# Weighing a quarter of the expert tiles on ScalarE instead of GpSimd

### What does this kernel compute?

```python
x = x + attention(layernorm(x))
h = layernorm(x)
probs = softmax(h @ gate_w.T + gate_b)             # 8 true and 2 null experts
combine_w = normalised weights of the top 2        # tokens x 8, zero where not chosen
expert_out = einsum('td,edh->teh', h, expert_w) + expert_b
x = x + einsum('te,teh->th', combine_w, expert_out)
```

### What does the change do?

For the expert tiles that ScalarE takes, the single copy of 128x512 becomes four activations of 128x128, each with its expert's weight per token as the scale, after a wait for the gate. GpSimd's multiply of these tiles is left out, with the wait behind it, and the count of its steps goes from 5 to 4.

```diff
-MIX_STEPS = 5
+MIX_STEPS = 4
...
                 e_taken(pool, f"e{t}a", b)
                 e_taken(pool, f"e{t}b", b)
-                pool.wait_ge(gate, GATE_STEPS * (b + 1))
-                if (f"e{t}b", b) in a_at:
-                    raw = slice(4 if (f"e{t}a", b) in d_at else 0, NE)
-                    four = [P, raw.stop - raw.start, P]
-                    pool.tensor_tensor(prod[:, t % 2, raw, :], prod[:, t % 2, raw, :],
-                                       combine_w[:, b % 2, t, raw].unsqueeze(2).to_broadcast(four),
-                                       ALU.mult).then_inc(mixed, 1)
-                    pool.wait_ge(mixed, n + 1)
-                    steps = 1
-                else:
-                    steps = 2
                 pool.tensor_tensor(sum4[:, :, :], prod[:, t % 2, 0:4, :], prod[:, t % 2, 4:8, :], ALU.add)\
-                    .then_inc(mixed, steps)
+                    .then_inc(mixed, 1)
...
                 else:
-                    take(b, name, prod_of(act, b, name).rearrange("p e d -> p (e d)"), bank[:, :])
+                    t, half = e_of(name)
+                    weighed = prod_of(act, b, name)
+                    a_made(act, name, b)
+                    act.wait_ge(gate, GATE_STEPS * (b + 1))
+                    for e in range(4):
+                        last = act.activation(weighed[:, e, :], bank[:, P * e:P * e + P], ACT.Identity,
+                                              scale=combine_w[:, b % 2, t, 4 * half + e:4 * half + e + 1])
+                    last.then_inc(a_done, 1)
```

More of the change, by code:

```diff
@@ L477, in mix @@
                 e_taken(pool, f"e{t}b", b)
-                pool.wait_ge(gate, GATE_STEPS * (b + 1))
-                if (f"e{t}b", b) in a_at:
-                    raw = slice(4 if (f"e{t}a", b) in d_at else 0, NE)
-                    four = [P, raw.stop - raw.start, P]
-                    pool.tensor_tensor(prod[:, t % 2, raw, :], prod[:, t % 2, raw, :],
-                                       combine_w[:, b % 2, t, raw].unsqueeze(2).to_broadcast(four),
-                                       ALU.mult).then_inc(mixed, 1)
-                    pool.wait_ge(mixed, n + 1)
-                    steps = 1
-                else:
-                    steps = 2
                 pool.tensor_tensor(sum4[:, :, :], prod[:, t % 2, 0:4, :], prod[:, t % 2, 4:8, :], ALU.add)\
-                    .then_inc(mixed, steps)
+                    .then_inc(mixed, 1)
+                pool.wait_ge(mixed, n + 1)
+                pool.tensor_tensor(sum2[:, :, :], sum4[:, 0:2, :], sum4[:, 2:4, :], ALU.add).then_inc(mixed, 1)
                 pool.wait_ge(mixed, n + 2)
-                pool.tensor_tensor(sum2[:, :, :], sum4[:, 0:2, :], sum4[:, 2:4, :], ALU.add).then_inc(mixed, 1)
+                pool.tensor_tensor(sum1[:, :], sum2[:, 0, :], sum2[:, 1, :], ALU.add).then_inc(mixed, 1)
                 pool.wait_ge(mixed, n + 3)
-                pool.tensor_tensor(sum1[:, :], sum2[:, 0, :], sum2[:, 1, :], ALU.add).then_inc(mixed, 1)
-                pool.wait_ge(mixed, n + 4)
                 if t == 0:
```

### What did one profiled run look like?

How to read it: one execution, slowest core, us unless ns; L and a number is a source line. 1 busy time by engine, 2 the same in 40 slices (tenths; PEclk the granted TensorE clock), 3 DMA queues, 4 the chain that set the end, 5 groups by cost and what they waited for, 6 DMA issues and landing times.

```text
span 486.9 us, 8624 instructions
## 1 busy us (share of the span) xinstructions
PE 457.1 (94%) x2884; PEld 152.6 (31%) x2886; DVE 428.5 (88%) x922; ACT 330.9 (68%) x635; POOL 268.7 (55%) x412
## 2 busy tenths in 40 slices
PE   6899999999999999999999999999999999999895
PEld 5433222432223322332223322332223322322241
DVE  6799899989899899989999899989998999975257
ACT  2126898786786768687786768687786777777410
POOL 7849371345355665748755665748753346152554
PEclk9999999998999999999999999999999999999999
DMA  7302100210021001200021001200021000000001
GB/s 260 131 24 84 35 3 13 94 35 3 1 86 54 1 3 63 93 8 1 24 88 51 2 2 62 96 6 3 23 81 58 3 3 24 3 1 26 0 1 43
DMA packets 19499, 19.40 MB, mean 40 GB/s; under 512 B 3832, under 2 KB 17022, under 8 KB 19455
## 3 DMA queue, kind: packets, MB, share of 16 engines
q1 hardware_dynamic: 18654, 18.19, 11.2%
q10 hardware_dynamic: 800, 0.66, 0.4%
HBM read 3.23 MB, written 2.10 MB: 11 GB/s over the span
## 4 chain that ended last, share of the span: by engine, by line
PE 59%; DVE 30%; ACT 5%; issue 3%; POOL 1%; DMA 0%; POOLq 0%; DVEq 0%; ACTq 0%
DVE neg_max L679 21%; PE pv_bank L909 18%; PE a_bank L877 12%; PE d_bank L988 7%; PE d_bank L891 5%; PE a_bank L988 3%; ACT probs L613 3%; PE a_bank L955 3%; PE d_bank L984 2%; PE d_bank L975 1%; ACT xn_t L576 1%; PE d_bank L959 1%; PE d_bank L965 1%; PE d_bank L929 1%; DVE ctx_tok L699 1%
## 5 line engine op out<-in xcount | busy, mean ns | idle before, releaser
L679 DVE TENSOR_REDUCE neg_max<-d_bank 128x1 f32<-128x512 f32 x512 | 324.0, 680 | 21.2 <-PE d_bank L891 19.8
L613 ACT ACTIVATE probs<-a_bank 128x512 f32<-128x512 f32 x512 | 274.2, 595 | 69.9 <-PE a_bank L877 68.7
L891 PE MATMUL d_bank<-k_rows,q_rows 64*128 64x512 bf16 x512 | 163.6, 384 | 5.6 <-DVE neg_max L679 3.4
L877 PE MATMUL a_bank<-q_rows,k_rows 64*128 64x512 bf16 x512 | 158.1, 383 | 9.9 <-ACT probs L613 3.2
L909 PE MATMUL pv_bank<-probs,v_ones 128*32 128x512 f32 x1024 | 137.3, 608 | 0.8 <-ACT probs L613 0.7
L877 PEld LDWEIGHTS a_bank<-q_rows,k_rows 64*128 64x128 bf16 x512 | 36.5, 94 | 158.1 <-ACT probs L613 109.9
L454 POOL TENSOR_TENSOR max_parts<-neg_max,zeros 128x16 bf16<-128x16 f32 x32 | 7.0, 220 | 95.6 <-DVE neg_max L679 95.5
L489 POOL TENSOR_TENSOR sum<-prod 128x512 f32<-128x512 f32 x29 | 36.8, 1271 | 22.2 <-DVE prod L717 19.8
L891 PEld LDWEIGHTS d_bank<-k_rows,q_rows 64*128 64x128 bf16 x512 | 37.4, 93 | 28.7 <-DVE neg_max L679 24.6
L988 PE MATMUL d_bank<-w_exp,xn_t 128*128 128x512 f32 x78 | 43.0, 639 | 0.0
L717 DVE TENSOR_TENSOR prod<-d_bank,combine_w 128x512 f32<-128x512 f32 x35 | 23.9, 685 | 15.1 <-PE d_bank L988 14.7
(11 more groups left out here) (123 smaller groups left out, 487.0 us busy)
## 6 DMA issues: line engine op xcount, KB each, us to landing
q_rows<-qk_parts SPq DMA_DIRECT2D x96, 64.0 KB, 2.1
k_rows<-qk_parts SPq DMA_DIRECT2D x86, 64.0 KB, 2.1
x_all<-x SPq DMA_DIRECT2D x8, 256.0 KB, 6.2
layer_out<-y SPq DMA_DIRECT2D x8, 256.0 KB, 2.0
k_rows<-qk_parts ACTq DMA_DIRECT2D x10, 64.0 KB, 2.2
w_exp<-experts SPq DMA_DIRECT2D x1, 512.0 KB
q_rows<-max_rows SPq DMA_DIRECT2D x32, 16.0 KB
q_rows<-zero_rows SPq DMA_DIRECT2D x6, 64.0 KB
```

What stands on the lines that cost most here:

```text
L613: act.activation(probs[:, a % NPROBS, :], a_tile("st", a)[:, :], ACT.Exp).then_inc(a_done, 1)
L679: V.reduce_max(neg_max[:, n % 2, t, c:c + 1], d_tile("s", u)[:, :], AX_X, negate=True)\
L877: T_.matmul(a_tile("st", a)[:, :], k_rows[b % 2][strip, pair, keys], q_rows[b % 2][strip, pair, :], start=True, stop=True).then_inc(a_fill ...
L891: T_.matmul(d_tile("s", u)[:, :], q_rows[b % 2][strip, pair, queries], k_rows[b % 2][strip, pair, :], start=True, stop=True).then_inc(d_fi ...
```

### How long did it take before?

| what | value |
|---|---|
| time, median of 3 runs | 488.47 us (488.18 to 488.79) |
| the profiled execution: its own time | 488.75 us |
| the profiled execution: its span | 486.9 us |
| PE busy | 457.1 us, 94% |
| DVE busy | 428.5 us, 88% |
| ACT busy | 330.9 us, 68% |
| POOL busy | 268.7 us, 55% |
| chain that ended last | PE 59%, DVE 30%, ACT 5%, issue 3%, POOL 1% |

### What was predicted before the run?

TensorE was taken to bound the kernel (94% busy, 59% of the chain). Stalls behind e0b and e1b of 5.9 us, less at most 0.1 us at the end, gave 494.0 us, 8 times in 10 between 490.2 and 497.5 us.

### What happened to the run time?

Slower: a run takes 0.88% more time than it did.

The kernel got slower. The changed kernel takes 492.81 us (median of 4 runs, 492.07 to 493.5) against 488.49 us of the kernel before in the same runs: a ratio of 1.0088, 95% interval 1.0071 to 1.0106, or about 4.3 us. The profiled execution took 492.8 us and has a span of 491.0 us, 4.1 us longer than that of before. TensorE's granted clock does not explain this: it was 1.00 (the upper of its two levels, 2.4 GHz) from 140 to 440 us in both traces, where most of the loss falls. It dipped earlier, to 0.83 between 20 and 40 us in the changed kernel and to 0.95 and 0.97 in the two stretches of 20 us from 100 us on in the kernel before. What this and all else leaves ahead of the first weighed tile is small: that tile starts at 127.12 us against 126.86 us, and these 0.26 us are not the change's.

The account below looks back on a forecast made before the run.

Parts of the forecast that it names:

- Four activations take 0.7 us longer than the copy: On ScalarE, four activations of 128 columns with a per-partition operand take about 1.3 us, 0.7 us more than the copy.
- Behind e0b all of this reaches TensorE, behind e1b most of it: At TensorE's transpose of the maxima: six e0b tiles at about 0.6 us, five e1b at about 0.45 us, 5.9 us.
- Nothing is lost behind the other weighed tiles, e2b and e3b: Behind e2b and e3b TensorE has more work before their bank comes round again; nothing was counted.
- GpSimd's multiplies are worth almost nothing before the end: GpSimd holds 1% of the chain, so the multiplies it loses are worth almost nothing before the end.
- The end gains at most 0.1 us, because VectorE's last sum does not come earlier: At the end GpSimd's shorter chain saves at most 0.1 us: VectorE's last sum ends at 484.38 us, GpSimd's at 484.50 us.
- The case for the other side: VectorE's ring of four banks absorbs the stalls, GpSimd's freed time brings tail and split maxima forward: about 487.3 us.

### Why was the prediction right, and where its terms were off?

The main cause is that TensorE waits for a PSUM bank. ScalarE held the bank of a weighed tile 1.14 us where the copy held it 0.585 us, and behind two tiles of each sequence (e0b and e1b) TensorE wants that very bank two slots later for the transpose of the row maxima. TensorE's waits for ScalarE's weighed tile at this transpose went from 1.0 to 5.9 us in all. With only these two groups of tiles weighed by ScalarE the kernel took 493.62 us against 488.53 us, more than all of the loss; with only the other two groups 487.86 us. With the order of two tasks turned round, so that TensorE has 1.05 us of other work before it needs the bank, the change took 487.22 us against 487.52 us without it: the same ScalarE work, no loss, and no such wait left.

- *Four activations take 0.7 us longer than the copy.* Right in kind, mis-sized: 0.55 us. The first activation of 128 columns takes 0.37 us (0.40 was estimated) and each further one adds (1.14 - 0.37) / 3 = 0.26 us (0.30 was estimated). The Trainium skill's page ScalarE: Activation LUTs, section What ACT_TABLE_LOAD costs, gives 186 ns and 0.833 ns a column, 93 ns more for a per-partition operand, and 93 ns of overlap between neighbours. An estimate by it is 0.39 us for one and 1.26 us for four, so the measurements lie 5 and 10% below.
- *Behind e0b all of this reaches TensorE, behind e1b most of it.* Right: the distance between the starts of the tiles e0b and e1b grew by 0.52 us and that from e1b to the next weighed tile, e2b, by 0.32 us, where 0.6 and 0.45 us were forecast. The forecast counted six tiles e0b and five tiles e1b, 5.9 us. Five of each make 5 x (0.52 + 0.32) = 4.2 us, and from the sixth e0b to the end the kernel took 0.28 us longer (88.45 against 88.17 us).
- *Nothing is lost behind the other weighed tiles, e2b and e3b.* Nearly right: 0.09 us a sequence behind e2b, 0.5 us in all.
- *GpSimd's multiplies are worth almost nothing before the end.* Wrong. Taken away alone, with ScalarE's copy left as it was (the weights of these tiles are then left out), the kernel took 487.53 us against 488.53 us (ratio 0.9971, 0.9957 to 0.9985). GpSimd held only 1% of the chain but was in VectorE's way: small VectorE steps of the gate with two inputs in SBUF took 0.18 us where GpSimd was idle and up to 0.77 us where it was at an addition, and ended just behind it. An earlier GpSimd spares VectorE some of that, 0.21 us a sequence.
- *The end gains at most 0.1 us, because VectorE's last sum does not come earlier.* Right: from the last copy of the normalised tokens (`xn2_t`) to the end it is 491.0 - 475.49 = 15.51 us, against 486.9 - 471.38 = 15.52 us before.

The sum as measured: 4.2 + 0.5 - 5 x 0.21 + 0.28 = 3.9 us. The spans differ by 4.1 us, of which 0.26 us lie ahead of the first weighed tile and so are not the change's; the medians differ by 4.3 us (3.5 to 5.2 us by the interval). The forecast of 494.0 us was 1.2 us high, mainly by two terms that err the same way: the stalls were put at 5.9 us, for the most part because the ScalarE time a tile was put too high, and GpSimd's gain of 1.05 us was left out. The 0.5 us behind e2b err the other way, and so does the addition: 488.5 + 5.9 - 0.1 is 494.3 us and not 494.0 us. The case for the other side, that VectorE absorbs the stalls from its ring of four banks, was not borne out; its second half, that GpSimd's freed time gives something back, was, though by another road than the one named: VectorE's shorter gate steps, and not an earlier tail.

### What carries over to other kernels?

When work moves onto an engine that drains a ring of banks, count how long it now holds the bank, and what the engine that fills the ring does in program order before it needs that bank again; busy shares (ScalarE 68%) say nothing about it. Such a loss can be taken away without touching the work, by putting other work of the filling engine in between: here two tasks changed places. Work taken off an engine that holds only 1% of the chain can still pay, if it stood in the way of an engine that holds more: 1.0 us here.

### What did the runs show of the hardware that was not expected?

- In the gate's stretches that were read, VectorE's small two-input steps on SBUF that met a GpSimd addition, subtraction or cast ended 0.05 to 0.06 us behind it: 40 columns took up to 0.77 us instead of 0.18 us. Steps that reduce a single input took 0.18 us beside GpSimd instructions too.
- Splitting one ScalarE read of a bank costs 0.15 to 0.19 us for each further piece: 512 columns took 0.585 us as a plain copy, 1.14 us in four scaled pieces (three further ones, with what the scale costs), and 1.74 us in eight (four further ones).
